# Order and buffering of the expert gathers, and placing of the row-maxima split, in a three-layer transformer kernel

## The edit

All 16 gathers are issued one after the other ahead of the scatters, each into its own buffer (the buffers lie in V, whose values are used up by then). The results have eight buffers instead of four. One set of semaphores serves both expert stages, with counts that go on from the first to the second. Ahead of the first pair TensorE runs six 512-column filler matmuls instead of eight 256-column ones. In the attention pipeline VectorE splits the maxima of heads 0 to 7 right after the eighth and those of heads 8 to 15 right after the sixteenth. TensorE transposes them in step 9 of the same batch and step 1 of the next (before: steps 10 and 2), and ScalarE copies them and issues the DMA in steps 9 and 1 (before: 11 and 3).

```diff
--- before.py
+++ after.py
@@ -21,8 +21,7 @@
 FC = F // P
 NR = NT + E - 1
 SHIFT = P - 2
-NX = 8
-NY = 4
+NY = 8
 E1 = E + 1
 WARM = 16
 DENSE = 12
@@ -163,9 +162,9 @@
         KW, KK = PR[:, 5 * CH:6 * CH], PR[:, 6 * CH:7 * CH]
         TWS = PR[:, 0:7 * P]
 
-        XS, XST, YS, W1S, MIDT = ([PR[:, o + i * w:o + (i + 1) * w] for i in range(n)]
-                                  for o, w, n in ((0, P, NX), (NX * P, P, 2), ((NX + 2) * P, P, NY),
-                                                  ((NX + 8) * P, F, 2), ((NX + 16) * P, F, 2)))
+        XST, YS, W1S, MIDT = ([PR[:, o + i * w:o + (i + 1) * w] for i in range(n)]
+                              for o, w, n in ((0, P, 2), (2 * P, P, NY), ((NY + 2) * P, F, 2), ((NY + 10) * P, F, 2)))
+        XS = [V[:, i * P:(i + 1) * P] for i in range(NT)]
         XALL = HAT
 
         SLOT1 = QP[:, 0:NT * P]
@@ -193,7 +192,8 @@
         s_core = sems("c", core_names)
         s_post = sems("e", ffn_names)
 
-        routed = [sems(f"rows{i}", "stored " + " ".join(f"out{j}" for j in range(NY)) + " " + " ".join(f"in{j}" for j in range(NX))) for i in range(2)]
+        rows = sems("rows", "stored " + " ".join([f"out{j}" for j in range(NY)] + [f"in{j}" for j in range(NT)]))
+        scatters = [len(range(j, NR, NY)) for j in range(NY)]
         prep = sems("prep", "repeated product blocks")
 
         post_ln = dict(var=s_post["v_var"], std=s_post["v_std"], hat=s_post["v_hat"], xt_ps=s_post["v_xt_ps"],
@@ -544,9 +544,9 @@
                         values(b - 2, 3, n // 2)
                     if odd and q > 0 and before:
                         values(b - 1, q - 1, n // 2 % 2)
-                    if n == 2 and before:
+                    if n == 1 and before:
                         maxima(b - 1, 1)
-                    if n == 10 and now:
+                    if n == 9 and now:
                         maxima(b, 0)
                     if n in (5, 6, 7, 8) and last_:
                         select(b - 2, n - 5)
@@ -606,13 +606,13 @@
                 for n in range(H):
                     if before:
                         exps(b - 1, n)
-                    if n == 3 and before:
+                    if n == 1 and before:
                         shift(b - 1, 1)
                     if n == 4 and last_:
                         raw(b - 2, 1)
                     if n == 12 and last_:
                         o_turned(b - 2)
-                    if n == 11 and now:
+                    if n == 9 and now:
                         shift(b, 0)
                     if n == 13 and before:
                         raw(b - 1, 0)
@@ -676,10 +676,9 @@
                 for n in range(H):
                     if now:
                         maximum(b, n)
-                    if n == 0 and before:
-                        high(b - 1, 1)
-                    if n == 1 and before:
-                        low(b - 1, 1)
+                        if n % 8 == 7:
+                            high(b, n // 8)
+                            low(b, n // 8)
                     if n == 4 and not now and before:
                         dve.wait_ge(s["added"], EARLY // 2)
                         if acc is U:
@@ -695,10 +694,6 @@
                     if n == 9 and last_:
                         invert(b - 2)
                         divide(b - 2)
-                    if n == 8 and now:
-                        high(b, 0)
-                    if n == 9 and now:
-                        low(b, 0)
                     if n == 15 and last_:
                         add(b - 2)
 
@@ -882,7 +877,7 @@
         def expert_reg(eng, i):
             return eng.value_load(EXI[0:1, i:i + 1], min_val=0, max_val=E - 1)
 
-        def ffn_post_pe(pe, s, rows, first_layer):
+        def ffn_post_pe(pe, s, turn, first_layer):
 
             def logits(t):
                 pe.wait_ge(s["v_xt"], t // 4 + 1)
@@ -926,13 +921,13 @@
             pe.wait_ge(s["experts"], 1)
             if first_layer:
                 pe.wait_ge(ld["moe"], 48)
-            warm(pe, WARM // 2)
+            dense(pe, DENSE // 2, 7)
             for k in range(NR + 2):
                 i = k
                 if i < NT:
-                    pe.wait_ge(rows[f"in{i % NX}"], 16 * (i // NX + 1))
+                    pe.wait_ge(rows[f"in{i}"], 16 * (turn + 1))
                     at_least(pe, s["x_tb"], i - 1)
-                    pe.transpose(bank[i % 2][:, 0:P], XS[i % NX], IDF[:, :]).then_inc(s["x_t"], 1)
+                    pe.transpose(bank[i % 2][:, 0:P], XS[i], IDF[:, :]).then_inc(s["x_t"], 1)
                 i = k - 1
                 if 0 <= i < NR:
                     pe.wait_ge(s["x_k"], i + 1)
@@ -975,7 +970,7 @@
                     act.wait_ge(s["mid"], i + 1)
                     act.activation(MIDT[i % 2], MIDT[i % 2], ACT.Relu).then_inc(s["relu"], 1)
 
-        def ffn_post_dve(dve, s, rows, first_layer, last_layer):
+        def ffn_post_dve(dve, s, turn, first_layer, last_layer):
             ln_variance(dve, post_ln, U, EARLY, EARLY, NT)
             ln_scale(dve, post_ln, EARLY, NT, 2)
             ln_hat(dve, post_ln, U, False, EARLY, NT)
@@ -1111,7 +1106,8 @@
                 i = k - 2
                 if 0 <= i < NR:
                     dve.wait_ge(s["down"], i + 1)
-                    at_least(dve, rows[f"out{i % NY}"], 16 * (i // NY))
+                    if i >= NY:
+                        dve.wait_ge(rows[f"out{i % NY}"], 16 * (turn * scatters[i % NY] + i // NY))
                     dve.tensor_tensor(YS[i % NY], bank[6 + i % 2][:, 0:P], B2R[:, bass.ds(expert[i] * P, P)], ALU.add)\
                         .then_inc(s["y"], 1)
             for c in range(NC):
@@ -1127,34 +1123,26 @@
                     for t in range(4 * c, 4 * c + 4):
                         stats(dve, X, t)
 
-        def ffn_post_pool(pool, s, rows, hr):
-            def fetch(i):
-                at_least(pool, s["x_t"], i - NX + 1)
-                pool.indirect_dma_start(XS[i % NX], None, bass.AP(hr, 0, [[P, T], [1, P]]),
-                                        bass.IndirectOffsetOnAxis(GIDS[:, i:i + 1], 0)).then_inc(rows[f"in{i % NX}"], 16)
-
-            pool.wait_ge(rows["stored"], 16 * NC)
+        def ffn_post_pool(pool, s, turn, hr):
+            pool.wait_ge(rows["stored"], 16 * NC * (turn + 1))
             pool.wait_ge(s["gids"], 1)
-            for i in range(NX - 1):
-                fetch(i)
+            for i in range(NT):
+                pool.indirect_dma_start(XS[i], None, bass.AP(hr, 0, [[P, T], [1, P]]),
+                                        bass.IndirectOffsetOnAxis(GIDS[:, i:i + 1], 0)).then_inc(rows[f"in{i}"], 16)
             pool.wait_ge(s["ids"], 1)
-            fetched = NX - 1
             for i in range(NR):
                 pool.wait_ge(s["y"], i + 1)
                 pool.indirect_dma_start(bass.AP(moe_out, 0, [[P, T + NR * P], [1, P]]),
                                         bass.IndirectOffsetOnAxis(IDS[:, i:i + 1], 0), YS[i % NY], None)\
                     .then_inc(rows[f"out{i % NY}"], 16)
-                if i % 3 < 2 and fetched < NT:
-                    fetch(fetched)
-                    fetched += 1
-
-        def ffn_post_sp(sp, s, rows, hr, last_layer):
+
+        def ffn_post_sp(sp, s, turn, hr, last_layer):
             for c in range(NC):
                 sp.wait_ge(s["v_hat"], 4 * c + 4)
                 sp.dma_start(bass.AP(hr, c * CH * P, [[P, P], [P * P, CH // P], [1, P]]),
                              HAT[:, c * CH:(c + 1) * CH].rearrange("p (t c) -> p t c", c=P)).then_inc(rows["stored"], 16)
             for i in range(NY):
-                sp.wait_ge(rows[f"out{i}"], 16 * ((NR - 1 - i) // NY + 1))
+                sp.wait_ge(rows[f"out{i}"], 16 * scatters[i] * (turn + 1))
             for c in range(NC):
                 sp.dma_start(GATH[:, c * CH:(c + 1) * CH].rearrange("p (t c) -> p t c", c=P),
                              bass.AP(moe_out, c * CH * P, [[P, P], [P * P, CH // P], [1, P]])).then_inc(s[f"back{c}"], 16)
...
```

More of the change, by code:

```diff
@@ L1386, in _ @@
                 else:
-                    ffn_post_sp(sp, s_post, routed[n // 2], hat_rows[n // 2], n == len(LAYERS) - 1)
+                    ffn_post_sp(sp, s_post, n // 2, hat_rows[n // 2], n == len(LAYERS) - 1)
                     k += 1
@@ L1453, in _ @@
                 if layer is FFN:
-                    ffn_post_pool(pool, s_post, routed[n // 2], hat_rows[n // 2])
+                    ffn_post_pool(pool, s_post, n // 2, hat_rows[n // 2])
                 k += 1
@@ L1499, in _ @@
                 if layer is FFN:
-                    ffn_post_dve(dve, s_post, routed[n // 2], n == 0, n == len(LAYERS) - 1)
+                    ffn_post_dve(dve, s_post, n // 2, n == 0, n == len(LAYERS) - 1)
                 k += 1
@@ L1518, in _ @@
                 if layer is FFN:
-                    ffn_post_pe(pe, s_post, routed[n // 2], n == 0)
+                    ffn_post_pe(pe, s_post, n // 2, n == 0)
                 k += 1
```

## The computation

```python
x = x + attn_a(layernorm(x))      # one causal head
x = x + ffn(layernorm(x))         # the layer below
x = x + attn_b(layernorm(x))      # 16 causal heads of width 8, low-rank q and k
x = x + ffn(layernorm(x))         # the layer below, same weights

def ffn(x):
    hn = layernorm(x, g1, b1)
    q, k, v = heads(hn @ wq + bq), heads(hn @ wk + bk), heads(hn @ wv + bv)   # 16 heads of 8
    x = x + softmax(q @ k.T / sqrt(8)) @ v @ wo + bo                          # no mask
    hn2 = layernorm(x, g2, b2)
    idx = argmax(hn2 @ gate_w + gate_b)                                       # one of 8 experts
    mid = relu(hn2 @ w1[idx] + b1[idx])                                       # 512 wide
    return x + mid @ w2[idx] + b2[idx]
```

## The kernel as it stood

| | |
|---|---|
| time, median of 3 runs | 791.87 us (790.41 to 796.94) |
| profiled execution: its time, its span | 795.07 us, 793.4 us |
| TensorE busy | 634.3 us (80%) |
| VectorE busy | 511.1 us (64%) |
| ScalarE busy | 382.2 us (48%) |
| GpSimd busy | 164.5 us (21%) |
| mean granted TensorE clock, share of full speed | 0.897 |
| the same, score batches of the first expert layer (70 to 230 us) | 0.93 |
| the same, first expert stage (244 to 322 us) | 0.83 |

### One profiled run, no edit

One profiled execution on the slowest core, in us unless ns is written; L12 is line 12 of the kernel. 1 busy time (PEld: TensorE's weight loads), 2 busy tenths in 40 slices (PEclk: granted clock), 3 DMA queues, 4 the chain that ended last, 5 costly groups with the idle time before them and its releaser, 6 DMA issues.

```text
span 793.4 us, 16034 instructions
## 1 busy us (share of the span) xinstructions
PE 634.3 (80%) x5663; PEld 431.9 (54%) x5663; DVE 511.1 (64%) x1206; ACT 382.2 (48%) x808; POOL 164.5 (21%) x272
## 2 busy tenths in 40 slices
PE   4887598889985868476799999966899989859673
PEld 2565145445554858353566676643355545458672
DVE  7486767677747536695577777456677767566444
ACT  2556056566751533164255555634366656615431
POOL 5205500000003644013000000007300000006532
PEclk8999599999995979697799999978799999967997
DMA  3176833222011100217623330007723430011104
GB/s 84 2 240 145 207 78 84 63 61 62 2 40 38 45 30 32 57 41 186 168 63 65 88 87 8 3 0 187 205 63 86 88 71 4 1 54 44 44 25 126
DMA packets 54437, 59.09 MB, mean 74 GB/s; under 512 B 10200, under 2 KB 46968, under 8 KB 50904
## 3 DMA queue, kind: packets, MB, share of 16 engines
q1 hardware_dynamic: 51000, 52.56, 27.2%
q0 software_dynamic: 2496, 5.12, 2.1%
q10 hardware_dynamic: 864, 0.39, 0.2%
HBM read 38.92 MB, written 18.74 MB: 73 GB/s over the span
## 4 chain that ended last, share of the span: by engine, by line
PE 48%; DMA 19%; DVE 15%; issue 7%; ACT 5%; POOL 4%; SPq 1%; ACTq 0%; DVEq 0%; POOLq 0%; PEldq 0%
DMA QS<-MT 12%; PE bank L457 8%; PE bank L501 7%; PE bank L473 7%; PE bank L942 4%; PE bank L953 3%; DMA PR<-hat_rows,GIDS 3%; DVE MN L637 3%; POOL moe_out L1144 3%; DMA KS<-k_parts 2%; DVE HAT L269 2%; PE bank L485 1%; PE bank L308 1%; PE bank L530 1%; PE bank L477 1%
## 5 line engine op out<-in xcount | busy, mean ns | idle before, releaser
L637 DVE TENSOR_REDUCE MN<-bank 128x2 f32<-128x512 f32 x384 | 257.9, 690 | 124.6 <-PE bank L457 75.0
L581 ACT ACTIVATE PR<-bank 128x512 f32<-128x512 f32 (+1 forms) x384 | 211.8, 564 | 166.5 <-PE bank L473 99.3
L473 PE MATMUL bank<-QS,KS 128*128 128x256 bf16 (+1 forms) x768 | 147.6, 266 | 27.4 <-DMA QS<-MT 26.1
L457 PE MATMUL bank<-KS,QS 126*128 126x256 bf16 (+1 forms) x768 | 157.8, 280 | 13.5 <-DMA KS<-k_parts 7.2
L501 PE MATMUL bank<-PR,VP 128*32 128x256 f32 (+1 forms) x1536 | 115.3, 373 | 0.7 <-ACT PR L581 0.7
L457 PEld LDWEIGHTS bank<-KS,QS 126*128 126x128 bf16 x768 | 66.2, 104 | 78.4 <-DVE MN L637 39.1
L473 PEld LDWEIGHTS bank<-QS,KS 128*128 128x128 bf16 x768 | 72.2, 99 | 50.3 <-DMA QS<-MT 31.0
L721 POOL COPY VP<-V 128x64 f32<-128x64 f32 x96 | 22.1, 236 | 359.8 <-PE bank L501 359.8
L1102 DVE TENSOR_TENSOR PR<-bank,B1C 128x512 f32<-128x512 f32 x46 | 31.8, 691 | 53.4 <-PE bank L942 53.4
L1144 POOL DMA_INDIRECT moe_out<-PR,IDS x46 | 45.7, 993 | 52.4 <-DVE PR L1115 47.6
L942 PE MATMUL bank<-PR 128*128 128x128 f32 x368 | 56.2, 303 | 0.2
(11 more groups left out here) (239 smaller groups left out, 889.4 us busy)
## 6 DMA issues: line engine op xcount, KB each, us to landing
QS<-q_parts SPq DMA_DIRECT2D x72, 192.0 KB
KS<-k_parts SPq DMA_DIRECT2D x72, 192.0 KB
q_parts<-QP SPq DMA_DIRECT2D x24, 192.0 KB, 5.5
k_parts<-KP SPq DMA_DIRECT2D x9, 384.0 KB, 5.6
q_parts<-QP SPq DMA_DIRECT2D x24, 128.0 KB, 4.8
W<-in_w SPq DMA_DIRECT2D x1, 2048.0 KB, 13.3
hat_rows<-HAT SPq DMA_DIRECT2D x8, 256.0 KB, 3.0
XT<-moe_out SPq DMA_DIRECT2D x8, 256.0 KB, 3.7
```

What stands on the lines that cost most here:

```text
L457: last = pe.matmul(d, QS[0:SHIFT, bass.ds(slot_of(b) + n * S + qt * P, P)], KS[0:SHIFT, bass.ds(slot_of(b) + n * S, w)], start=True, stop= ...
L473: last = pe.matmul(d, KS[:, bass.ds(slot_of(b) + n * S + kt * P, P)], QS[:, bass.ds(slot_of(b) + n * S + lo, S - lo)], start=True, stop=no ...
L581: act.activation(PR[:, (n % 8) * CH:(n % 8) * CH + w], bank[2 + n % 2][:, 0:w], ACT.Exp, scale=HEAD_SCALE).then_inc(s["exped"], 1)
L637: dve.tensor_reduce(out=o, in_=bank[n % 2][:, :].rearrange("p (t k) -> p t k", k=S), axis=AX_X, op=ALU.max, negate=True).then_inc(s["maxed ...
```

## A guess before measuring

The prediction took TensorE to bound both the expert stage and the score batches. From 791.9 us it took 30 us for the experts and 16 us for the score batches: 746 us, range 733 to 764.

## Measured

Faster: a run takes 6.3% less time than it did.

| | before | after |
|---|---|---|
| median of 10 runs | 792.67 us | 746.65 us |
| lowest to highest | 790.41 to 800.4 us | 738.19 to 758.0 us |
| ratio, 95% interval | | 0.937 (0.9324 to 0.9415) |
| profiled execution: its time, its span | 795.07 us, 793.4 us | 750.88 us, 749.2 us |

The change made the kernel faster by 6.3%, 50 us by the ratio and 46 us by the medians. The ratio leaves out the longer runs of the changed kernel, of which the profiled execution is one, and the medians do not.

The account below looks back on a forecast made before the run.

Parts of the forecast that it names:

- The 30 us of the expert stage: Expert stage, run twice: TensorE's eight steps take 15.2 us instead of 30.1; all 14.9 us back, twice.
- The 16 us of the score batches: Score batches: of TensorE's 26 us of waits for the shift rows, 16 come back through earlier split and copy.
- The step on the buffers: Expert stage: scatters start later but catch up at 1.27 us against 1.90; eight result buffers cover the delay.
- the steady waits: Score batches: TensorE's waits for shift rows, 1.61 us in the batch shown; copying 1.5 us earlier removes about the whole wait.
- the fills at layer starts: Score batches: with new small waits of ScalarE's exponentials, the rest of the 26 us not regained; these fills shrink by little.
- The feared loss: Score batches: ScalarE's 1.1 us copy and issue stalls TensorE in each of 48 halves, 53 us, giving 815 us; slower 0.02.

## Looking back

### Why the prediction was right in its sum, and wrong about the score batches

The measured ratio, 0.937, is some 743 us from 792.67, and the median is 746.65 us; the prediction said 746. The 30 us of the expert stage came as forecast. The 16 us of the score batches came by other ways than forecast, so that their size fits is luck.

**The expert stage: right, and sized right.** The prediction took the eight steps of TensorE that stood for late gathers from 30.1 us to 15.2 and counted 30 us for two stages. The steps now take 15.19 us, the stages shrink by 15.6 and 15.9 us, and with the expert stage changed alone the ratio was 0.9594, 32 us (27 us by the medians). This is the larger part of the outcome: a gather no longer stands behind a scatter that waits for a result. The step on the buffers held as well. The first scatter is issued 20.5 us after the first gather, and eight buffers cover that; with four, VectorE waited 4.5 us for a buffer and the two stages grew by 6.4 and 5.5 us. The filler matmuls were not tried apart.

**The score batches: the size near, the step wrong.** The prediction said that the copy of the shift rows, issued 1.5 us earlier, would take away the steady waits (26.1 us in 18 waits, of which 16 would come back), and that the fills at layer starts would shrink by little. The first did not come, and the second held in some executions only. Below, the lead-in of a layer is the time from its first maximum to its first shifted scores.

- The steady waits stayed. Without the first wait of the first and of the second layer they add up to 18.4 us before and 17.2 us after, and the batch that waited 1.61 us waits 1.61 us again. With the copies alone put back to their late steps, the ratio was 0.936 for 0.937; by the trace the layers then took 3.0 us more from their first to their last shifted scores. The reason is that the shift rows arrive at the end of a burst of six loads of QS and KS for a later batch: in steady batches they were used 8.6 to 9.9 us after the first load of the burst, whether issued 2.6 or 4.1 us after it. With those loads cut to one row in 24 the waits went (48.3 to 4.0 us by the sum over TensorE and its weight loads), and the time fell by another 23 us. The prediction had read a wait "for the shift rows" as a wait for their issue; it was one for the loads that run beside them. The busy share of the DMA engines between 120 and 155 us of the kernel before, in 40 slices of 0.875 us, in tenths, could have told it:

```profile
DMA  7800000000000689786861000000000068877777
```

The second block begins at 131 us and ends at about 140 us; TensorE is released at 140.20 us.

- The gain came from the earlier split and transposes, in two places. One is the lead-in. With the split moved alone, transposes and copies late, the ratio was 0.9397 against 0.9594 (16 us, give or take 10). In the first layer the late split fell into a GpSimd addition of 4.5 us and stood still for 4.2 us, and the shift rows left 2.7 us behind the first load of a burst; with the early split, done ahead of the addition, they left 1.0 us ahead of that load, and the lead-in fell from 19.07 to 11.27 us. In the second layer they left 0.1 us ahead of the load burst instead of 1.8 us behind it, and the lead-in fell from 14.97 to 10.76 us. Together that is 12.0 us. With the split early in the first batch of each layer alone the ratio was 0.9415.
- The other place is TensorE's steady batches, for which the prediction had no term but the waits. With the split moved alone, the time from the first to the last shifted scores fell from 379.4 to 369.9 us over the three layers. In the profiled execution of the whole change this is where most of the score batches' gain lies: 379.7 us before, 366.4 us after, 13.3 us, while its lead-ins gave only 2.5 us. The steps of TensorE around a transpose of the maxima, with the same matmuls in them, fell from 85.3 to 71.4 us, which is as much. Of this, 4.1 us in 16 waits were waits for the split, all gone after; why the rest went when the transposes moved to another place among the matmuls, no run tells.

So the main cause of the outcome is shown: 32 us from gathers that wait for nothing. The other 18 us (give or take 8) come from the earlier split and transposes and hardly from the earlier copies: up to 12 us in two lead-ins, and 10 to 13 us in the steady batches, most of it in the steps around the transposes. The shares differ from execution to execution.

**The feared loss.** The prediction's way to a slower time was a stall of TensorE for ScalarE's copy in every half batch, 53 us in all. The idle time of TensorE and its weight loads behind the exponentials grew only from 9.3 to 16.3 us.

**What the profiled execution missed.** Its lead-in in the first layer took 18.27 us, as before the change (18.37). VectorE's first split operation started 0.02 us behind the GpSimd addition:

```profile
86.59 4.49 POOL L873 TENSOR_TENSOR U<-U,BOR 128x2048 f32<-128x2048 f32 x1
86.61 4.50 DVE L649 CAST MHL<-MN 128x16 bf16<-128x16 f32 x1
```

In the five profiles of experiments with an early split in that batch it came first, and the lead-in took 11.2 to 11.3 us. So the change wins a race there by 0.25 to 1.14 us (from the end of the split to the start of the addition), and can lose it. That this makes the change's times spread more (738 to 758 us) is argued, not shown; if it does, the gain to expect is that of the medians, 46 us.

### What to carry to other kernels

Transfers that wait for nothing belong ahead of transfers that wait, in an engine that issues in order, with as many buffers behind as the delay needs. A wait for a small DMA is not a wait for its issue: look at what else the DMA engines carry, before moving the issue. When an operation is moved, compare the whole step around it before and after, and not the waits alone. Look at the first pass of a pipeline by itself, since a short operation there can stand behind another engine's long one, or a small transfer behind a burst, and no later pass shows it.

### What the runs showed of the hardware

**A short VectorE operation can stand for the whole of a GpSimd one.** A 128 x 16 cast from SBUF to SBUF took 0.17 us alone and 4.50 us when it started 0.02 us behind a GpSimd addition of 4.49 us; a subtraction with both inputs in SBUF took 0.18 us alone and 4.20 us. A maximum read from PSUM ran beside the same addition at its usual 0.69 us. The Trainium skill, "SBUF — State Buffer", section "Who interferes with whom", says that VectorE and GpSimd share a pair of ports that one of them holds for a whole instruction, that a cast in a 2-port mode or an operation with two SBUF inputs has to wait for it, and that who comes first decides. The numbers of this paragraph agree with the waiting; that the cast ran in such a mode, and that GpSimd would wait if VectorE came first, no run here shows.

**A small transfer from another queue lands at the end of a burst.** The shift rows are 8 KB, issued by ScalarE while SyncE's six loads of 192 KB run. In steady batches in which TensorE waited for them they were used 8.6 to 9.9 us after the first of these loads; in two lead-ins where the first load was issued behind them, within 3.5 us of their own issue. With the loads cut to one row in 24 the waits fell from 48.3 to 4.0 us. The Trainium skill, "DMA: Bandwidth & Descriptors", section "Issuing engines are not separate DMA queues", says that transfers of all issuing engines run on the same 16 engines and interleave. The fall of the waits with small loads agrees. By its section "Queues, rings and completion order" an engine takes turns between queues packet by packet, which alone would let 8 KB through early, and a semaphore's increment lands only behind all earlier writes of that engine, which would give the late landing seen. No run here tells which of the two holds the rows back.
